# One kernel, two edits: matrix multiplies of the routed experts regrouped by output half, and the input loads split over two queues

## The edit

It has two parts. In the second layer of the routed experts, one group of 16 multiplies into two banks of `pF` with one addition of 128 x 1024 becomes two groups of 8 multiplies into one bank each, with one addition of 128 x 512 each; the group for the second half of the columns follows the whole group for the first half. At the start, the four loads of `x`, until now on one queue, are issued by two engines, two loads each, and all engines wait for all loads of inputs and constants before the join; the waits inside the first layer norm and the router go.

```diff
 def ph_load():
+        dx2.take(16 * 2)
         def f(e):
-            for i in range(4):
+            for i in range(2):
                 if i > 0:
                     e.wait_ge(dx.h, 16 * i)
...
+        def f2(e):
+            for i in range(2, 4):
+                if i > 2:
+                    e.wait_ge(dx2.h, 16 * (i - 2))
+                dst = x_sb[:, i * 4096:(i + 1) * 4096].rearrange("p (tt d) -> p tt d", d=1024)
+                e.dma_start(out=dst, in_=xs[:, i * 4:(i + 1) * 4, :]).then_inc(dx2.h, 16)
+        P.on("scalar", f2)
...
-        for name in ("tensor", "vector", "scalar"):
+        for name in ENGINES:
+            P.wait(name, dx)
+            P.wait(name, dx2)
+            P.wait(name, dcst)
+            P.wait(name, dcstg)
             P.wait(name, vc)
-        P.wait("tensor", dcst, 16)
...
 def emit_routed():
                 for half in range(2):
                     for ttp in range(2):
-                        r0 = ttp * 2
-                        tt = c * 4 + half * 2 + ttp
-                        pf2 = pF[:, r0 * 512:(r0 + 2) * 512]
+                        for dc in range(2):
+                            r = ttp * 2 + dc
+                            tt = c * 4 + half * 2 + ttp
+                            pf = pF[:, r * 512:(r + 1) * 512]
...
-                            for el in range(G):
-                                e.wait_ge(vc.h, needs[el])
-                                for hk in range(2):
-                                    for dc in range(2):
-                                        if (i == 2 * G - 1 and dc == 1
-                                                and prevt2 > 0):
+                                for el in range(G):
+                                    e.wait_ge(vc.h, needs[el])
+                                    for hk in range(2):
+                                        if i == 2 * G - 1 and prevt2 > 0:
                                             e.wait_ge(tc.h, prevt2)
                                         ins = e.matmul(
-                                            out=pf2[:, dc * 512:(dc + 1) * 512],
+                                            out=pf,
...
-                        def fev(e, pf2=pf2, tt=tt, need=tm):
-                            e.wait_ge(tc.h, need)
-                            xt = x_sb[:, tt * 1024:(tt + 1) * 1024]
-                            e.scalar_tensor_tensor(out=xt, in0=pf2, scalar=0.5, in1=xt,
+                            def fev(e, pf=pf, tt=tt, dc=dc, need=tm):
+                                e.wait_ge(tc.h, need)
+                                xt = x_sb[:, tt * 1024 + dc * 512:tt * 1024 + (dc + 1) * 512]
+                                e.scalar_tensor_tensor(out=xt, in0=pf, scalar=0.5, in1=xt,
```

More of the change, by code:

```diff
@@ L155, in build_nc @@
     P = Prog()
-    HMS = {}
     ctr = {e: Ctr(nc, stack, f"c_{e}", prog=P, eng=e) for e in ENGINES}
@@ L162, in build_nc @@
     dx = Ctr(nc, stack, "dx")
+    dx2 = Ctr(nc, stack, "dx2")
     dcst = Ctr(nc, stack, "dc")
@@ L188, in ph_load @@
         xs = x_in.rearrange("(tt p) d -> p tt d", p=128)
-        nx = dx.take(16 * 4)
+        nx = dx.take(16 * 2)
+        dx2.take(16 * 2)
         def f(e):
-            for i in range(4):
+            for i in range(2):
                 if i > 0:
@@ L241, in ph_load @@
         P.on("vector", fmemset)
-        for name in ("tensor", "vector", "scalar"):
+        for name in ENGINES:
[3 more added lines that the diff above has]
+            P.wait(name, dcstg)
             P.wait(name, vc)
-        P.wait("tensor", dcst, 16)
-        HMS["dx"] = dx
-        HMS["dcst_all"] = dcst.n
-        HMS["dcstg_all"] = dcstg.n
     def emit_ln():
         sqs = [0] * NT
-        dxh = HMS.get("dx")
         for tt in range(NT):
             xt = x_sb[:, tt * 1024:(tt + 1) * 1024]
-            if dxh is not None and tt % 4 == 0:
-                P.wait("vector", dxh, 16 * (tt // 4 + 1))
-                P.wait("scalar", dxh, 16 * (tt // 4 + 1))
             vc.take()
@@ L361, in emit_router @@
     def emit_router(level=3):
[L362 to L366, removed]
         exp_done = [0] * NT
@@ L483, in emit_router @@
         HMS["tr_ev"] = list(tr_ev)
+    HMS = {}
     def emit_routed(mlevel=4):
@@ new lines, in emit_routed, with fmm2 @@
+                        for dc in range(2):
+                            r = ttp * 2 + dc
+                            tt = c * 4 + half * 2 + ttp
+                            pf = pF[:, r * 512:(r + 1) * 512]
+                            prevt2 = tc.n
+                            tm = tc.take(auto=False)
+                            def fmm2(e, g=g, pg=pg, half=half, ttp=ttp, dc=dc, pf=pf,
+                                     needs=tuple(el_mult_done), need_free=f_bank_free[r],
+                                     prevt2=prevt2, sgate=f_bank_scc_gate[r],
+                                     w2h=(tuple(grp_w2) if (c == 0 and half == 0
+                                          and ttp == 0 and dc == 0) else ())):
+                                for hh_, nn_ in w2h:
+                                    e.wait_ge(hh_.h, nn_)
+                                if sgate > 0:
+                                    e.wait_ge(scc.h, sgate)
+                                if need_free > 0:
+                                    e.wait_ge(vc.h, need_free)
+                                i = 0
+                                for el in range(G):
+                                    e.wait_ge(vc.h, needs[el])
+                                    for hk in range(2):
+                                        if i == 2 * G - 1 and prevt2 > 0:
@@ L658, in fmm2 @@
                                             skip_group_check=True)
[L659 to L664, removed]
-                        def fev(e, pf2=pf2, tt=tt, need=tm):
-                            e.wait_ge(tc.h, need)
-                            xt = x_sb[:, tt * 1024:(tt + 1) * 1024]
-                            e.scalar_tensor_tensor(out=xt, in0=pf2, scalar=0.5, in1=xt,
[L670 to L674, removed]
+                                        i += 1
+                                ins.then_inc(tc.h, 1)
+                            P.on("tensor", fmm2)
+                            f_bank_scc_gate[r] = 0
+                            ve = vc.take()
+                            def fev(e, pf=pf, tt=tt, dc=dc, need=tm):
+                                e.wait_ge(tc.h, need)
+                                xt = x_sb[:, tt * 1024 + dc * 512:tt * 1024 + (dc + 1) * 512]
+                                e.scalar_tensor_tensor(out=xt, in0=pf, scalar=0.5, in1=xt,
+                                                       op0=ALU.mult,
+                                                       op1=ALU.add).then_inc(vc.h, 1)
+                            P.on("vector", fev)
+                            f_bank_free[r] = ve
                 hsw_mm2_done[pg] = tc.n
```

## What the kernel has to compute

```python
x = x + 0.5 * ffn(layernorm(x))           # then attention, then ffn again
probs = softmax(xf @ router_w + router_b)
tw, ti = top_k(probs, 8);  tw = tw / sum(tw)
def body(acc, p):                          # 64 experts: W1 1024x256, W2 256x1024
    W1, B1, W2, B2, e = p
    h = silu(xf @ W1 + B1) @ W2 + B2
    cw = sum(where(ti == e, tw, 0.0), axis=-1)
    return acc + cw[:, None] * h
routed = scan(body, zeros_like(xf), ...)
return routed + shared                     # shared: two dense MLPs, 1024x2048x1024
```

## Where the time went without the edit

| what | value |
|---|---|
| time, median of 2 runs | 7190.36 us (7037.87 to 7342.85) |
| the profiled execution's own time | 6714.5 us |
| its span, slowest core | 6712.9 us |
| spans of the 8 cores | 6693.6 to 6712.9 us |
| mean granted clock of TensorE, all cores | 0.933 to 0.934 |
| TensorE (PE) busy | 5270.3 us, 79% of the span |
| VectorE (DVE) busy | 1803.7 us, 27% |
| ScalarE (ACT) busy | 1401.1 us, 21% |
| chain that ended last, TensorE's share | 77% |

### Profiler output for the unedited kernel

The page is one execution under the profiler, slowest core; times in us unless marked ns, Lnnn a source line. Parts: engine busy times, 40 slices in busy tenths (PEclk is TensorE's granted clock), DMA queues, the critical chain, the costliest instruction groups (busy, mean ns, idle before and its releaser), DMA issues.

```text
span 6712.9 us, 73067 instructions; the slowest of 8 cores (6693.6 to 6712.9 us)
## 1 busy us (share of the span) xinstructions
PE 5270.3 (79%) x23328; PEld 2297.2 (34%) x23328; DVE 1803.7 (27%) x2184; ACT 1401.1 (21%) x3135; POOL 228.1 (3%) x288
## 2 busy tenths in 40 slices
PE   2788888888888878995675588878788888887998
PEld 1333333333333333442222233333333333333443
DVE  4222222222222221113113422222222222222111
ACT  3211111111211112223112311111211111111221
POOL 0000000000000000000000000000000000000000
PEclk9999999999999999997787699999999999999999
DMA  4121111212311102201000211121221111110311
GB/s 93 16 35 26 26 26 26 29 26 29 43 27 26 26 13 38 51 13 26 13 1 1 38 26 26 26 29 26 42 31 26 26 26 26 29 26 14 59 26 63
DMA packets 194293, 196.29 MB, mean 29 GB/s; under 512 B 6176, under 2 KB 137408, under 8 KB 193938
## 3 DMA queue, kind: packets, MB, share of 16 engines
q0 software_dynamic: 189056, 174.44, 17.8%
q1 hardware_dynamic: 4882, 17.18, 0.7%
HBM read 357.54 MB, written 8.39 MB: 55 GB/s over the span
## 4 chain that ended last, share of the span: by engine, by line
PE 77%; ACT 8%; DVE 7%; issue 5%; DMA 1%; ACTq 0%; DVEq 0%; SPq 0%; POOLq 0%; PEldq 0%
PE pA L566 29%; PE pF L651 26%; PE pA L735 7%; PE pF L788 7%; ACT hs_tmp L591 4%; DVE arena L613 4%; PE pB L557 3%; PE pA L896 2%; PE pB L896 2%; ACT smdum L597 1%; DVE sm L258 1%; ACT uT L353 1%; DVE sm L848 1%; ACT scr L858 1%; DMA arena<-sw 1%
## 5 line engine op out<-in xcount | busy, mean ns | idle before, releaser
L566 PE MATMUL pA<-uT,arena 128*128 128x512 bf16 x8192 | 2039.7, 406 | 0.0
L651 PE MATMUL pF<-arena 128*128 128x512 bf16 x8192 | 1789.5, 379 | 0.0
L591 ACT ACTIVATE hs_tmp<-pA,b1T_sb 128x512 f32<-128x512 f32 x1024 | 705.1, 689 | 3770.1 <-PE pA L566 3747.9
L613 DVE TENSOR_TENSOR arena<-hs_tmp,pB 128x512 bf16<-128x512 f32 x1024 | 704.1, 688 | 2437.4 <-ACT smdum L597 2379.2
L566 PEld LDWEIGHTS pA<-uT,arena 128*128 128x128 bf16 x8192 | 844.9, 103 | 1028.9 <-issue 261.6
L651 PEld LDWEIGHTS pF<-arena 128*128 128x128 bf16 x8192 | 800.8, 98 | 967.8 <-issue 5.3
L669 DVE SCALAR_TENSOR_TENSOR x_sb<-pF,x_sb 128x1024 f32<-128x1024 f32 x512 | 627.0, 1225 | 1051.7 <-PE pF L651 1051.7
L557 PE MATMUL pB<-cwT,id_bf 128*128 128x512 bf16 x512 | 207.0, 404 | 885.9 <-DVE arena L613 866.7
L735 PE MATMUL pA<-uT,arena 128*128 128x512 bf16 x2048 | 450.1, 382 | 38.7 <-DMA arena<-sw 38.7
L788 PE MATMUL pF<-arena 128*128 128x512 bf16 x2048 | 454.4, 379 | 23.0 <-ACT smdum L760 20.1
L557 PEld LDWEIGHTS pB<-cwT,id_bf 128*128 128x128 bf16 x512 | 49.6, 97 | 1123.1 <-issue 1123.1
(11 more groups left out here) (125 smaller groups left out, 985.3 us busy)
## 6 DMA issues: line engine op xcount, KB each, us to landing
arena<-w POOLq DMA_DIRECT2D x256, 512.0 KB, 14.0
arena<-sw POOLq DMA_DIRECT2D x16, 2048.0 KB, 20.4
x_sb<-x SPq DMA_DIRECT2D x4, 2048.0 KB, 9.7
out<-x_sb SPq DMA_DIRECT2D x4, 2048.0 KB, 6.8
arena<-wk POOLq DMA_DIRECT2D x1, 2048.0 KB, 14.7
arena<-wv POOLq DMA_DIRECT2D x1, 2048.0 KB, 13.4
arena<-wq POOLq DMA_DIRECT2D x1, 2048.0 KB, 13.3
apat<-c_apat SPq DMA_DIRECT2D x1, 256.0 KB
```

The source lines that it names most:

```text
L566: ins = e.matmul(out=pA[:, hk * 512:(hk + 1) * 512], lhsT=av(s * SLOT + dk * 256 + hk * 128, 128), rhs=uT[:, dk * 2048 + c * 512:dk * 2048 ...
L591: e.activation(out=hs_tmp[:, hk * 512:(hk + 1) * 512], in_=pA[:, hk * 512:(hk + 1) * 512], func=AF.Silu, bias=b1T_sb[:, hk * 64 + eidx:hk ...
L613: e.tensor_tensor(out=hsw_dst, in0=hs_tmp[:, hk * 512:(hk + 1) * 512], in1=pB[:, pg * 512:(pg + 1) * 512], op=ALU.mult).then_inc(vc.h, 1)
L651: ins = e.matmul(out=pf2[:, dc * 512:(dc + 1) * 512], lhsT=av(HSW_OFF + pg * 4096 + el * 1024 + hk * 512 + (half * 2 + ttp) * 128, 128), r ...
```

## Timing with the edit

Run time went up by 3.2%.

The changed kernel is slower: the ratio of its time to that of the kernel before is 1.032, with a 95% interval from 1.0298 to 1.0342. In some executions the cores of a die run at a lower granted clock and the time is longer, and the two times that the prediction started from (7037.87 and 7342.85 us) lie above all that is compared here: 6713.42 to 6715.4 us before, 6922.56 to 6933.24 us after, and for one experiment a core of the undisturbed die. The profiled spans are 6712.9 and 6922.7 us, a difference of 209.8 us.

The account below looks back on a forecast made before the run. The prediction took TensorE to bound the routed experts, busy for 79% of the span. It summed 7190 us, 140 us of waiting and 5 us at the start to 7335 us, in a range from 7090 to 7490 us.

Parts of the forecast that it names:

- The starting time: Base of the sum, the time of the kernel before: 7190 us, to which 140 and 5 us were added.
- The clock: Routed experts: last expert's 16 multiplies sometimes take 5.01 us; rarer slow stretches return up to 179 us, or loss grows.
- The wait for the last expert's products: Second layer, each of 128 chunks: 6 multiplies ahead instead of 12 leave TensorE idle 1.09 us, 140 us in sum.
- The narrow additions off the path: Second layer of the routed experts: smaller additions on VectorE end off the path, with no term in the sum.
- The start: Before the first layer norm: two queues for x, but all wait for GpSimd's last load; 5 us more, within 10.

## Looking back

### Why the prediction was wrong, and where it was right

The direction and the mechanism of the main loss were right. Two terms of the sum were not: the time it started from, and the clock, which it set to zero. A time of 7335 us was forecast, in a range from 7090 to 7490 us, and 6922.56 to 6933.24 us were measured; a loss of 145 us was forecast, 2.0% of the starting time, and about 210 us, 3.2% (1.0298 to 1.0342), was measured. The main cause of the loss is the order of the second layer's multiplies in the first token tile of each chunk: TensorE now waits there 1.00 us for the last expert's products, 128 us in all, and the longer chunk came with a slower clock for 78.5 us more. With that tile alone put back to alternating halves, and everything else of the change left in, the kernel took 6717.29 us, where the kernel before takes 6713.89 to 6715.4 us and the changed one 6922.56 to 6933.24 us.

- **The starting time: a step that failed.** The sum was 7190 + 140 + 5, and 7190 us is the median of the two times at hand, while every row it used came from an execution that took 6714.5 us, 476 us less. The prediction gave no reason for preferring the one, and the kernel before measured 6713.42 to 6715.4 us in the comparison. From 6714.5 us the same terms give about 6860 us.
- **The clock: a step that failed.** The prediction named it as the way to end not slower, said that it could as well add to the loss, and then left it out of the sum. It added 78.5 us. The first layer's multiplies, whose code did not change, went from a mean of 406 to 418 ns, because more experts ran in part at 1.2 GHz (granted clock 0.50) behind TensorE's old 2.25 us waits, and took 5.30 us instead of 3.61 us for 16 multiplies: 166 of the 512 on the slowest core, where 121 did before.
- **The wait for the last expert's products: right.** The prediction counted 1.09 us for each of 128 chunks, because only 6 multiplies instead of 12 come ahead of the first one that needs those products. Measured: the seventh multiply starts 2.31 us after the first, of which 1.31 us is work; 1.00 us is lost, 128 us in all. By the prediction's rows the 12 multiplies of the kernel before lasted 0.22 us beyond the products, and there TensorE had no idle time ahead of the second layer.
- **The narrow additions off the path: right.** They make VectorE busy for 707.8 us instead of 627.0 us, and the kernel with the first tile put back kept them and took 6717.29 us, within 2.4 us of the middle of the kernel before.
- **The start: right, and small.** 5 us were forecast, and 5.6 us are seen in the two traces (first layer norm at 54.51 us, before at 48.89 us). The loads of x on two queues bring the last constant of the queue forward, but all engines now wait for GpSimd's last small load. This was read from the traces; the start was not run alone. The kernel with the first tile put back kept the new start too; those 2.4 us are all that this kernel lost, with its first-layer multiplies busy for 2036.4 us instead of 2039.7 us.

Why the clock fell oftener: not because TensorE was idle longer. With the pause filled by four multiplies (idle time ahead of the second layer 0.7 us instead of 108.9 us, chunk as long as in the changed kernel) the mean stayed at 418 ns and the time at 6922.71 us. With no wait ahead of the second layer at all, but eight more multiplies at the end of each chunk of the kernel before, the mean rose to 423 ns, and the kernel took 6997.76 us where the added work explains 6895 us. What these kernels share with the changed one is a longer chunk; the kernel with the first tile put back, whose chunk has the old length, has the old 406 ns. The falls can be counted: the turn of an expert, from its spreading multiply to the next one or to the second layer, is long when the clock falls in it, by 1.4 us or more, and otherwise within 0.4 us of its usual length. Counted on six cores of each kernel (three for the one with the first tile put back), beside the length of a chunk in which no turn is long:

| kernel | chunk without a long turn | long turns of 512 |
|---|---|---|
| before | 36.01 us | 119 to 121 |
| first tile put back | 36.01 us | 118 to 120 |
| changed | 37.02 us | 143 to 166 |
| pause filled | 37.02 us | 145 to 167 |
| eight more multiplies | 37.43 us | 175 to 184 |

So the number of falls goes with the length of the chunk, whether the added time is idle or busy. That the length itself decides is argued from these three lengths and not shown further, and it is not all: in the changed kernel two cores differ by 23 long turns. The Trainium skill, "TensorE: Matmul & The Clock Gate", section "What's actually happening", says that the activity of TensorE is judged in a free-running rhythm that does not start with the kernel. The traces fit that without proving it: in one chunk of the changed kernel the clock fell behind the waits of 2.25 us ahead of the second and the fourth expert, and not behind the equal one ahead of the third. How the number of falls follows from the length stays open.

### What to carry to other kernels

Before a loop over two outputs is turned inside out, count the instructions that stand ahead of the first one which waits for the last producer, and compare their time with the producer's chain: here 12 multiplies covered it, by an estimate with 0.22 us to spare, and 6 left 1.00 us open, 128 times. It was enough here to put the first tile into the order that hides the wait; the other tiles kept the new order at no cost. Where the clock falls and rises inside a loop, time added to the loop can cost more than itself: here 1.00 us of waiting came out as 1.66 us a chunk, and 1.42 us of added multiplies as 2.2 us. So the clock's stretches are a term of the sum with a range of their own, not zero. And a loss read from one execution is added to that execution's time.

### What was not expected of the hardware

- With more busy time in the loop the mean granted clock was lower, 0.920 to 0.923 instead of 0.933 to 0.934. Eight multiplies more a chunk cost 128 x 1.42 = 182 us by themselves, and some 100 us more through the first layer's multiplies (mean 406 to 423 ns).
- Cores that run the same program, each on its own sequence, ended 40 us apart, 6882.7 us at a granted clock of 0.930 and 6922.7 us at 0.924, with 143 and 166 long turns. In the kernel before all cores lie within 6693.6 to 6712.9 us, at 0.933 to 0.934.
- The clock fell in first-layer experts, soon after they had begun again behind waits of 2.25 us. The second layer was not touched: its mean is 379 ns before and after, with the 1.00 us pause in it.
